# One of seven products of a gate/up unit pair split again into seven products of quarters

### What is the reference?

```python
x = L0_attn_u                                    # 1 x 8192 x 2048
x = x + butterfly_layer(layernorm(x))            # low-rank layer, rank 64
y = layernorm(x)
Wg = (gate_w - 128.0) * gate_scale[:, None]      # 8192 x 2048, values of 0..255
Wu = (up_w - 128.0) * up_scale[:, None]
Wd = (down_w - 128.0) * down_scale[:, None]      # 2048 x 8192
h = silu(y @ Wg.T) * (y @ Wu.T)
out = x + h @ Wd.T
```

### What was edited?

In a pair of gate and up units, P4 of the gate and P4 of the up share the input T4. Both are now taken as one product: the gate's A22 stands on top of the up's A22, cut in quarters (each 128 rows by 512 of the contraction, times 512 by 256 tokens), in the same seven-product form. Each of its seven products is four matmuls of 256 columns, 28 in all, and all are issued in the up unit; the two P4s of eight matmuls of 512 columns are gone from gate and up units (down units keep theirs). DVE makes four sums of weight quarters at the end of each gate unit, four sums of input quarters once, and in the up unit eight additions that put the results together in place of two. The gate's lower left tile is thus finished in the up unit. The ring of raw weight buffers shrinks from three to two, and the conversion that reuses a gate's weights waits for the quarters.

```diff
-NR = 3
+NR = 2
...
+    def wq(n, name, k):
+        if name in ("a11", "a12"):
+            return wk(n + 1, A22, k + (4 if name == "a12" else 0))
+        if name == "a22":
+            return wk(n, A22, 4 + k)
+        i = ("s1", "s2", "s3", "s4").index(name)
+        return wk(n, (S2, S1)[i // 2], 4 * (i % 2) + k)
...
 # PE, in the order of issue within a unit: behind P1
+                if what == 1:
+                    E = PB[(n - 1) % 2][3]
+                    t.wait_ge(u3_done, n)
+                    t.wait_ge(wq_done, 4 * pq + 2)
...
+                    for k in range(4):
+                        t.matmul(E[:, Q:H], wq(n - 1, "s2", k), xqk("t2", k),
+                                 start=(k == 0), stop=(k == 3))
+                    for k in range(4):
+                        mm = t.matmul(E[:, 0:Q], wq(n - 1, "a11", k), xqk("b11", k),
+                                      start=(k == 0), stop=(k == 3))
+                    mm.then_inc(q16_mm, 1)
...
 # behind P7
+                if what == 1:
+                    t.wait_ge(u2q_done, pq + 1)
+                    for k in range(4):
+                        t.matmul(E[:, 0:Q], wq(n - 1, "a12", k), xqk("b21", k),
+                                 start=False, stop=(k == 3), skip_group_check=True)
+                    for k in range(4):
+                        mm = t.matmul(E[:, Q:H], wq(n - 1, "a22", k), xqk("t4", k),
+                                      start=(k == 0), stop=(k == 3))
+                    mm.then_inc(q24_mm, 1)
...
 # behind P5
+                if what == 1:
+                    t.wait_ge(u3_done, n + 1)
+                    t.wait_ge(wq_done, 4 * (pq + 1))
...
+                        t.matmul(BD[:, 0:Q], wq(n - 1, "s3", k), xqk("t3", k),
...
+                        mm = t.matmul(BD[:, Q:H], wq(n - 1, "s1", k), xqk("t1", k),
...
-                for k in range(NP):
-                    mm = t.matmul(BD, wk(n, A22, k), mv(T4, k), start=False, stop=(k == NP - 1),
-                                  skip_group_check=True)
-                mm.then_inc(p4_mm, 1)
+                if what == 2:
...
 # behind P3
+                if what == 1:
+                    t.wait_ge(q5_rd, pq + 1)
+                    for k in range(4):
+                        mm = t.matmul(BD[:, Q:H], wq(n - 1, "s4", k), xqk("b22", k),
+                                      start=False, stop=(k == 3), skip_group_check=True)
+                    mm.then_inc(q3_mm, 1)
...
 # ACT
+                elif n >= NW and unit(n - NW)[1] == 0:
+                    s.wait_ge(q24_mm, quart(n - NW) + 1)
+                    s.wait_ge(wq_done, 4 * (quart(n - NW) + 1))
...
 # DVE
+            def quarter_sums(n, p):
+                v.wait_ge(conv, 2 * (n + 2))
+                v.tensor_add(wq_all(n, "s1"), wq_all(n, "a21"), wq_all(n, "a22")).then_inc(wq_done, 1)
+                v.wait_ge(wq_done, 4 * p + 1)
+                v.tensor_sub(wq_all(n, "s2"), wq_all(n, "s1"), wq_all(n, "a11")).then_inc(wq_done, 1)
+                v.tensor_sub(wq_all(n, "s3"), wq_all(n, "a11"), wq_all(n, "a21")).then_inc(wq_done, 1)
+                v.wait_ge(wq_done, 4 * p + 2)
+                v.tensor_sub(wq_all(n, "s4"), wq_all(n, "a12"), wq_all(n, "s2")).then_inc(wq_done, 1)
...
+                if what == 1:
+                    E = PB[(n - 1) % 2][3]
+                    v.wait_ge(q1_cp, pq + 1)
+                    v.tensor_add(tsq(n - 1, C11, 0), E[:, Q:H], tsq(n - 1, C11, 1)).then_inc(u2q_done, 1)
...
                     h_tile(B22, j, o22, m2, 3)
+                    y = ts(n - 1, U3)
+                    v.wait_ge(q24_mm, pq + 1)
+                    v.tensor_add(tsq(n, P1, 0), E[:, 0:Q], tsq(n, U3, 0)).then_inc(q_done, 1)
+                    v.tensor_add(tsq(n, U3, 1), tsq(n - 1, C11, 0), tsq(n, U3, 1)).then_inc(q_done, 1)
+                    v.wait_ge(q75_mm, pq + 1)
+                    v.tensor_add(tsq(n - 1, C11, 1), BD[:, 0:Q], tsq(n - 1, C11, 0)).then_inc(q_done, 1)
+                    v.wait_ge(q_done, 4 * pq + 3)
+                    v.tensor_add(y.rearrange("p (h s) -> p h s", h=2),
+                                 tsq(n - 1, C11, 1).unsqueeze(1).to_broadcast([128, 2, Q]),
+                                 y.rearrange("p (h s) -> p h s", h=2)).then_inc(q_done, 1)
+                    v.wait_ge(q_done, 4 * pq + 4)
+                    v.tensor_add(sgq(2, 1), BD[:, Q:H], tsq(n - 1, U3, 1)).then_inc(q5_rd, 1)
+                    v.tensor_add(sgq(2, 0), E[:, Q:H], tsq(n - 1, U3, 0)).then_inc(c21_done, 1)
...
                 v.tensor_add(o12, BC, ts(n, U2)).then_inc(c12_done, 1)
+                if what == 0:
+                    if n == 0:
+                        x_quarters(2)
+                    quarter_sums(n, pq)
...
                     h_tile(T3, j, o12, m, 1)
-                    h_sums(gr, j)
+                    h_sums3(gr, j)
+                    v.wait_ge(q3_mm, pq + 1)
+                    v.tensor_add(tsq(n, P1, 1), BD[:, Q:H], tsq(n, U3, 1)).then_inc(c21_done, 1)
+                    v.wait_ge(silu_done, 3 * (hb_n - 1) + 3)
+                    v.wait_ge(c21_done, n + 1)
+                    h_tile(B21, j, o21, m2, 2)
+                    h_sum4(gr, j)
```

More of the change, by code:

```diff
@@ L16 @@
 H = 512
+Q = 256
 KC = 16
@@ L123, in build_nc @@
     rcol = sb("rcol", [128, 3 * 8], BF16)
-    t3x = sb("t3x", [128, T], BF16)
+    with nc.sbuf_tensor("t3x", [128, T], BF16) as t3x:
+        pass
+    xq = sb("xq", [128, 3 * 4 * Q], F16)
     t3w = sb("t3w", [65, D], BF16)
@@ L226, in build_nc @@
     std_silu = sem("std_silu")
+    xq_done = sem("xq_done")
+    wq_done = sem("wq_done")
+    q16_mm = sem("q16_mm")
+    q24_mm = sem("q24_mm")
+    q75_mm = sem("q75_mm")
+    q3_mm = sem("q3_mm")
+    q1_cp = sem("q1_cp")
+    u2q_done = sem("u2q_done")
+    q5_rd = sem("q5_rd")
+    q_done = sem("q_done")
     p1_mm = sem("p1_mm")
@@ L328, in ts, with quart, wq_all, xqk @@
         return ts_sb[n % 2][:, i * H:(i + 1) * H]
+    def quart(n):
+        gr, what, j = unit(n)
+        return NP * gr + j - 1 if what < 2 and n >= 0 else None
+    def wq(n, name, k):
[5 more added lines that the diff above has]
+        return wk(n, (S2, S1)[i // 2], 4 * (i % 2) + k)
+    def wq_all(n, name):
+        lo = {"a11": 0, "a12": H, "a21": 0, "a22": H}.get(name)
+        if lo is not None:
+            return wblk(n + 1 if name in ("a11", "a12") else n, A22)[:, lo:lo + H]
+        i = ("s1", "s2", "s3", "s4").index(name)
+        return wblk(n, (S2, S1)[i // 2])[:, (i % 2) * H:(i % 2 + 1) * H]
+    QB = {"b11": (0, 0), "t3": (0, Q), "b21": (4, 0), "b22": (4, Q)}
+    QT = {"t1": 0, "t2": 1, "t4": 2}
+    def xqk(name, k):
+        if name in QB:
+            k0, lo = QB[name]
+            o = ((T4 - T1) * NP + k0 + k) * H + lo
+            return xt[:, o:o + Q]
+        o = (QT[name] * 4 + k) * Q
+        return xq[:, o:o + Q]
+    def xq_all(name):
+        if name in QB:
+            k0, lo = QB[name]
+            return xall(T4)[:, k0:k0 + 4, lo:lo + Q]
+        o = QT[name] * 4 * Q
+        return xq[:, o:o + 4 * Q].rearrange("p (k s) -> p k s", s=Q)
+    def tsq(n, i, hh):
+        return ts_sb[n % 2][:, i * H + hh * Q:i * H + (hh + 1) * Q]
+    def sgq(i, hh):
+        return sg_sb[:, i * H + hh * Q:i * H + (hh + 1) * Q]
     def sg(i):
@@ L354, in _ @@
                 y.dma_start(raw_sb[u % NR][:, :], w_d[u, :, :]).then_inc(raw_in[u % NR], 16)
-                ci = res_chunk(u - 6)
+                ci = res_chunk(u - 5)
                 if ci is not None and ci > 0:
@@ L668, in _ @@
                 mm.then_inc(p1_mm, 1)
+                pq = quart(n)
+                if what == 1:
+                    E = PB[(n - 1) % 2][3]
+                    t.wait_ge(u3_done, n)
+                    t.wait_ge(wq_done, 4 * pq + 2)
+                    if n == 1:
+                        t.wait_ge(xq_done, 4)
+                    for k in range(4):
[5 more added lines that the diff above has]
+                    mm.then_inc(q16_mm, 1)
                 t.wait_ge(s_done, 4 * n + 3)
@@ L695, in _ @@
                 mm.then_inc(p5_mm, 1)
+                if what == 1:
[3 more added lines that the diff above has]
+                        t.matmul(BD[:, 0:Q], wq(n - 1, "s3", k), xqk("t3", k),
+                                 start=(k == 0), stop=(k == 3))
+                    for k in range(4):
+                        mm = t.matmul(BD[:, Q:H], wq(n - 1, "s1", k), xqk("t1", k),
+                                      start=(k == 0), stop=(k == 3))
+                    mm.then_inc(q75_mm, 1)
                 t.wait_ge(p1_cp, n + 1)
                 for k in range(NP):
+                    if fresh and k == NP - 1:
+                        t.wait_ge(h_done, 4 * NP * (gr + 1))
                     mm = t.matmul(BA, wk(n, A12, k), mv(B21, k), start=False, stop=(k == NP - 1),
@@ L711, in _ @@
                                  zx[:, lo:hi], start=True, stop=True).then_inc(res_mm, 1)
[L712 to L716, removed]
```

(72 more changed lines are left out.)

### What does the profiler show before the change?

How to read it: one execution, slowest core, us unless ns; L and a number is a source line. 1 busy time by engine, 2 the same in 40 slices (tenths; PEclk the granted TensorE clock), 3 DMA queues, 4 the chain that set the end, 5 groups by cost and what they waited for, 6 DMA issues and landing times.

```text
span 1261.0 us, 17410 instructions; the slowest of 8 cores (1258.5 to 1261.0 us)
## 1 busy us (share of the span) xinstructions
PE 1235.0 (98%) x5710; PEld 554.7 (44%) x5710; DVE 814.8 (65%) x1306; ACT 640.1 (51%) x587; POOL 108.5 (9%) x121
## 2 busy tenths in 40 slices
PE   3999999999999999999999999999999999999998
PEld 0344444444444444444444444444444444444443
DVE  7497777775546777776455666676445677567454
ACT  3366535445564544445565454444656535445561
POOL 7400000001110000000111000000111000000111
PEclk9799999999999999999999999999999999999999
DMA  9911342243766324333676211101667111111665
GB/s 282 328 57 67 79 106 75 75 101 72 146 119 149 84 68 106 79 84 68 133 131 139 65 35 50 51 34 51 120 132 135 50 50 41 44 51 34 124 120 107
DMA packets 33767, 121.16 MB, mean 96 GB/s; under 512 B 3936, under 2 KB 4144, under 8 KB 33680
## 3 DMA queue, kind: packets, MB, share of 16 engines
q0 software_dynamic: 11472, 41.24, 21.8%
q1 hardware_dynamic: 21760, 78.65, 18.7%
q10 hardware_dynamic: 448, 0.15, 0.1%
HBM read 69.97 MB, written 50.33 MB: 95 GB/s over the span
## 4 chain that ended last, share of the span: by engine, by line
PE 97%; DMA 2%; DVE 0%; SPq 0%; ACT 0%; issue 0%; DVEq 0%; ACTq 0%
PE bank L718 13%; PE bank L724 13%; PE bank L682 13%; PE bank L698 13%; PE bank L667 13%; PE bank L689 13%; PE bank L694 13%; PE bank L626 2%; DMA x_sb<-u_in 2%; PE bank L510 1%; PE bank L710 1%; PE bank L618 1%; PE bank L616 1%; PE bank L529 1%; PE bank L523 0%; PE bank L594 0%
## 5 line engine op out<-in xcount | busy, mean ns | idle before, releaser
L797 ACT ACTIVATE w<-raw,n 128x2048 f16<-128x2048 uint8 x188 | 366.4, 2000 | 0.0
L821 ACT COPY ts<-bank 128x512 f32<-128x512 f32 x94 | 55.1, 587 | 260.6 <-PE bank L667 260.5
L1139 DVE TENSOR_TENSOR ts<-bank,ts 128x512 f32<-128x512 f32 x93 | 64.3, 692 | 160.9 <-PE bank L682 160.9
L718 PE MATMUL bank<-xt,w 128*128 128x512 f16 x496 | 117.2, 379 | 0.0
L682 PE MATMUL bank<-xt,w 128*128 128x512 f16 x496 | 117.2, 379 | 0.0
L667 PE MATMUL bank<-xh,w 128*128 128x512 f16 x496 | 117.2, 379 | 0.0
L698 PE MATMUL bank<-xh,w 128*128 128x512 f16 x496 | 117.2, 379 | 0.0
L689 PE MATMUL bank<-xh,w 128*128 128x512 f16 x496 | 117.2, 379 | 0.0
L694 PE MATMUL bank<-xt,w 128*128 128x512 f16 x496 | 117.2, 379 | 0.0
L724 PE MATMUL bank<-xh,w 128*128 128x512 f16 x496 | 117.2, 379 | 0.0
L1146 DVE TENSOR_TENSOR ts<-bank,ts 128x512 f32<-128x512 f32 x93 | 64.3, 692 | 40.9 <-PE bank L689 40.9
(11 more groups left out here) (197 smaller groups left out, 1653.6 us busy)
## 6 DMA issues: line engine op xcount, KB each, us to landing
raw<-w_d SPq DMA_DIRECT2D x96, 512.0 KB, 3.4
out_d<-ts POOLq DMA_DIRECT2D x62, 512.0 KB, 7.5
x_sb<-u_in SPq DMA_DIRECT2D x8, 1024.0 KB, 20.1
out_d<-x_sb SPq DMA_DIRECT2D x16, 512.0 KB, 19.0
xs<-u_in SPq DMA_DIRECT2D x16, 512.0 KB, 4.4
out_d<-xs POOLq DMA_DIRECT2D x16, 512.0 KB, 5.4
sg_sb<-out_d SPq DMA_DIRECT2D x2, 512.0 KB, 10.0
out_d<-sg_sb SPq DMA_DIRECT2D x4, 256.0 KB, 2.9
```

Source lines behind the costliest of these rows:

```text
L718: mm = t.matmul(BD, wk(n, A22, k), mv(T4, k), start=False, stop=(k == NP - 1), skip_group_check=True)
L797: s.activation(w_sb[(n + 2) % NW][:, b * WB:(b + 2) * WB], raw_sb[(n + 2) % NR][:, b * WB:(b + 2) * WB], AF.Identity, bias=n128[:, :]).the ...
L821: s.copy(ts(n, P1), BA).then_inc(p1_cp, 1)
L1139: v.tensor_add(ts(n, U2), BB, ts(n, P1)).then_inc(u2_done, 1)
```

### How long did it take before?

| What | Value |
|---|---|
| Time, median of 3 runs | 1262.72 us (1262.29 to 1263.26) |
| Time of the profiled execution | 1262.59 us |
| Its span on the slowest core | 1261.0 us |
| PE busy | 1235.0 us (98%) |
| DVE busy | 814.8 us (65%) |
| ACT busy | 640.1 us (51%) |
| Share of PE in the chain that ended last | 97% |
| Each of the seven product lines in that chain | 13% |
| Granted PE clock, most of the span | 0.9 or more of full speed |

### What was expected?

PE was taken to bound the kernel wherever the change acts. Residual pairs were to come out even; the 16 others were to save 6.1 us less about 1.5 us, giving 1258 us, range 1250 to 1268.

### What happened to the run time?

Slower: a run takes 0.57% more time than it did.

The changed kernel took 1269.78 us (median of 5 runs) beside 1263.18 us for the kernel before on the same chips. The ratio is 1.0057, with a 95% interval of 1.0045 to 1.0069: it is slower by about 0.6%, or 7 us. One of the five runs of the changed kernel took 1342.45 us, with four cores at a lower granted clock (0.93 to 0.95 instead of 0.99), and such slow runs count in the medians of this document but in no ratio, interval or trace.

The account below looks back on a forecast made before the run.

Parts of the forecast that it names:

- PE's saving: Per gate/up pair, PE loses 16 matmuls of 512 columns (3.46 us) and gains 28 of 256 (3.08 us): 0.38 us.
- The place of the largest wait: Start of the up unit: PE stalls about 0.4 us in each of 15 residual pairs, awaiting two DVE weight sums.
- The gain that was to be left: 16 pairs without the residual keep 0.38 us each, 6.1 us, less about 1.5 us.
- DVE's added load: Per pair, DVE gains eight additions and four float16 sums and loses two additions: 3.9 us more.
- The start of the down units: As each down group begins, PE stalls about 0.3 us because the last up unit's sums come later.
- The way to the other side: DVE's chain 1.2 us over PE's in residual pairs, or 256-column matmuls at 0.13 us: about 1270 us (slower: 0.25).
- The buffers: Two raw weight buffers should do, as a unit still lasts 10 us or more.

### Why was the prediction wrong?

The forecast was 1258 us, 1250 to 1268, and faster at 0.6; the kernel came out at 1269.78 us, slower by 0.6%. A pair is a gate unit and the up unit behind it; quarter products are the seven new products of four 256-column matmuls, all in the up unit; P1 is the up unit's first product, P3 the last full product of a unit, and the residual pairs are those whose gate carries a tile of the residual.

- **PE's saving was about right.** It was put at 3.46 us less and 28 matmuls of 256 columns at an estimated 0.11 us, 0.38 us a pair. In the timelines, eight of these matmuls take 0.87 us from start to start, 0.109 us each, so 3.05 us and a saving of 0.40 us, 12.5 us in 31 pairs. The Trainium skill, page "TensorE: Matmul & The Clock Gate", section "Back-to-back issue gap", gives 262 cycles at 2.4 GHz as the gap of a 256-column matmul by itself, 0.109 us; the trace agrees, with 0.109 us in a stream with new weights for each.
- **The place of the largest wait was right; its size, and the pairs in which it was put at nothing, are the step that failed.** I named the start of the up unit, where the first quarter product follows P1 and needs a sum of weight quarters that DVE makes behind the gate's last addition. I expected a stall of 0.4 us there in the residual pairs, from DVE's load, and none in the others, because DVE has free time in them. But the path is a chain of latencies: the gate's P3 ends, DVE's addition on it, a first sum, a second that reads it (0.52 us from start to start, where sums that do not depend on each other start 0.34 us apart), the hand-over to PE. Together that is 1.97 us from P1's start even when DVE is idle before it, beside the 1.73 us that PE spends in P1. So PE is 0.24 us late in the pairs without the residual, and 0.66 us late in most residual pairs. Over the 31 pairs the first quarter products were 15.2 us late, where I had taken off 6.0 us, and that is more than the whole saving of 12.5 us.
- **The gain that was to be left.** Sixteen pairs without the residual were to give 6.1 us. There are 15 of them (16 gates carry the residual), and they gave 0.56 us; the 16 residual pairs, which were to come out even, got 5.6 us longer. In the first of these the first quarter product was 1.55 us late, behind the one-time sums of input quarters, which the forecast gave no time. Besides, the gate's P3, with P4 gone from in front of it, comes 0.08 us late in 14 pairs without the residual, 1.1 us in all, and the last quarter product 0.03 us late in nearly every pair, 1.3 us in all; both were put at nothing.
- **DVE's added load was too high.** It was put at 3.9 us a pair and measured at 2.6 to 2.8 us of busy time. I took an instruction's length for its cost: the 256-column additions last 0.42 us but start 0.34 us apart when neither reads the other's result, and 512-column ones start 0.60 to 0.61 us apart at 0.69 us long. By these spacings the sum comes to 3.1 us; what takes off the rest was not measured apart. The Trainium skill, page "VectorE: DVE Perf Modes", section "The TRN2 errata", gives (N+151)/0.96 ns for an fp32 addition. That makes an estimate of 0.424 us at 256 columns; the trace agrees for the length, 0.415 to 0.425 us, while the spacing of independent ones in the queue is shorter.
- **The start of the down units** was put at 0.3 us each (the 1.5 us taken off held 0.3 us more, of no named source) and measured at 0.57 us, 2.3 us in all. With one 0.68 us weight sum moved behind the sums of h, each of these units went from 12.66 to 12.09 us.
- **The way to the other side** was given as DVE's chain running 1.2 us over PE's in the residual pairs, or as 256-column matmuls at 0.13 us, for 1270 us. The time was met, by neither: DVE was busy for 86% of such a pair, and the matmuls took 0.109 us. That the figure fits is luck.
- **The buffers** were right: the ring of two raw buffers and the conversion's new wait (2.1 us of ACT's idle time in a pair) show in no wait of PE's.

The main cause, shown: DVE makes the sums of weight quarters too late in its queue, behind an addition that waits for PE's last product of the gate, so PE stands at the first quarter product of each up unit for 0.66 us (most pairs with the residual) or 0.24 us (without). With the four sums moved ahead of that addition, the same instructions took 1258.1 us instead of 1269.78, 0.5% faster than the kernel before (ratio 0.9953, interval 0.9935 to 0.9971), PE did not wait there from the second pair on, and the pairs went from 24.90 to 24.24 us (with the residual) and from 24.12 to 23.87 us (without), beside 24.60 and 24.18 us in the kernel before.

DVE works its queue strictly in the order of the program; the Trainium skill, page "PSUM — Partial Sum Buffer", section "Engine vs sequencer instructions", says so (strict FIFO), and the timelines agree: in the pair without the residual DVE is idle for 0.44 us before the gate's last addition, with sums behind it whose inputs are there already, as the run that moved them ahead shows.

### What carries over to other kernels?

When work moves from a bound engine to a helper, the helper's free time is not the test; the path from the last thing that the new work stands behind to the first instruction that needs it is. Write that path out with its spacings (a dependent operation costs more than an independent one) and compare it with the time that the bound engine spends meanwhile: here 1.97 beside 1.73 us ate more than half of a 0.40 us gain. In an ordered queue, put work whose inputs are ready ahead of the instruction that waits, and above all ahead of one that waits for the engine which will need the work. And where a product is taken away, look at what it hid: the one behind it now comes earlier to its own wait (here P3, 0.08 us).

### What did the runs show of the hardware?

- Two DVE additions of 256 columns that are 0.42 us long start 0.34 us apart; where the second reads the first through a semaphore (the sums of 512 float16 columns, also 0.42 us long), the distance is 0.52 us. So here a dependency between neighbours in DVE's queue cost 0.18 us.
- Matmuls of 256 columns with new weights for each take 0.109 us from start to start at full granted clock, 1% more than half of the 0.216 us of 512 columns: the weight loads stay hidden behind them.
- A pair held 21.4 us of DVE work in 24.24 us (88%) with PE waiting for only 0.03 us of it, once the sums stood early.
- From the end of a DVE sum to the start of the matmul that takes it as weights, 0.14 us pass (743.04 to 743.18 us in the timeline of the changed kernel).
